# Y's part from the chunk states: one matmul per chunk for both heads, decay multiplied on VectorE

### What is the reference?

```python
proj = hidden_states @ in_proj_w.T
gate, hBC, dt = jnp.split(proj, [INTER, INTER + CONV_DIM], axis=-1)
...
Lmat = jnp.exp(segsum(A_dt))
Gm = jnp.einsum('bclhn,bcshn->bclsh', Cc, Bc)
M = Gm * Lmat.transpose(0, 2, 3, 4, 1)
Y_diag = jnp.einsum('bclsh,bcshp->bclhp', M, X)
...
sdo = jnp.exp(A_cs).transpose(0, 2, 3, 1)
Y_off = jnp.einsum('bclhn,bchpn->bclhp', Cc, prev_states) * sdo[..., None]
y = (Y_diag + Y_off).reshape(b, L, H, P) + D_res
xg = scan_out * jax.nn.silu(gate)
...
return normed @ out_proj_w.T
```

### What does the change do?

The matmuls of the diagonal part no longer share their sum in the bank with those from the chunk states. The latter now use plain C as the moving operand, take the states of both heads as one 128-column weight, and write to the bank that held the chunk states. The table csdo (decay times C) is gone. In its place a new buffer lb2 holds the cumulative sums for each channel row, is loaded by two DMAs and passed through Exp after step 7; VectorE multiplies the bank with it and adds it to y1. Loads and waits are adapted, the last block's outputs come three steps earlier, and the history of block 1 is 125 columns, not 65.

```diff
-        return (125, 65, 49, 39, 31, 27, 25, 21)[b]
+        return (125, 125, 49, 39, 31, 27, 25, 21)[b]
...
                     if b >= 1:
-                        sp.wait_ge(v_csdo, b)
+                        sp.wait_ge(v_dd, 2 * b)
                     sp.dma_start(out=lbc[:, :], in_=scr_acs[2 * b:2 * b + 2, :].rearrange("h t -> (h t)")
                                  .rearrange("(o f) -> o f", o=1).broadcast_to((128, 2048))).then_inc(d_lbc, 16)
...
+                if b < NB:
+
+                    if b >= 1:
+                        sp.wait_ge(v_ys, 2 * b)
+                    for h in range(2):
+                        sp.dma_start(out=lb2[h * 64:(h + 1) * 64, :], in_=scr_acs[2 * b + h:2 * b + h + 1, :]
+                                     .broadcast_to((64, 1024))).then_inc(d_lb2, 16)
...
                 if b > 0:
-                    pe.wait_ge(v_stt, 15 * (b - 1) + (7 if part == 0 else 15))
+                    pe.wait_ge(v_y2, 2 * (b - 1) + part + 1)
...
             def outputs(b, part):
-                pb = bank[5 + part]
+
+                pb, pb2 = bank[5 + part], bank[3 + part]
                 if part == 0:
                     pe.wait_ge(v_em, 2 * b + 2)
-                    pe.wait_ge(v_csdo, b + 1)
                     pe.wait_ge(v_xdt, 2 * b + 2)
-                pe.wait_ge(a_stb, 2 * b + part + 1)
+                    pe.wait_ge(d_c[b % 2], 16 * (b // 2 + 1))
                 if b > 0:
                     pe.wait_ge(v_y1, 2 * (b - 1) + part + 1)
                 for j in range(4):
...
                                   xdt[:, c * 128 + h * 64:c * 128 + h * 64 + 64], em[:, o:o + 128],
-                                  start=True, stop=False, skip_group_check=True)
-                    for h in range(2):
-                        o = h * 1024 + c * 128
-                        mm = pe.matmul(pb[h * 64:(h + 1) * 64, j * 128:(j + 1) * 128],
-                                       stb[:, c * 128 + h * 64:c * 128 + h * 64 + 64], csdo[:, o:o + 128],
-                                       start=False, stop=True, skip_group_check=True)
+                                  start=True, stop=True, skip_group_check=True)
+                pe.wait_ge(a_stb, 2 * b + part + 1)
+                for j in range(4):
+                    c = part * 4 + j
+                    mm = pe.matmul(pb2[:, j * 128:(j + 1) * 128], stb[:, c * 128:(c + 1) * 128],
+                                   gcb[b % 2][1][:, c * 128:(c + 1) * 128], start=True, stop=True,
+                                   skip_group_check=True)
                 mm.then_inc(t_y, 1)
...
-                    if s == 12:
+                    if s == (12 if b < 63 else 9):
                         outputs(b, 0)
-                    if s == 13:
+                    if s == (13 if b < 63 else 10):
                         outputs(b, 1)
...
             def decays(b):
                 ve.wait_ge(d_lbc, 16 * (b + 1))
                 if b > 0:
-                    ve.wait_ge(t_y, 2 * b)
                     ve.wait_ge(a_stb, 2 * b)
...
-                ve.wait_ge(a_sdo, b + 1)
-                ve.wait_ge(d_c[i], 16 * (b // 2 + 1))
-                ve.tensor_tensor(
-                    csdo[:, :].rearrange("n (h t) -> n h t", h=2), lbc[:, :].rearrange("n (h t) -> n h t", h=2),
-                    gcb[i][1][:, :].rearrange("n (o t) -> n o t", o=1).broadcast_to((128, 2, 1024)), ALU.mult
-                    ).then_inc(v_csdo, 1)
...
                                         d_sb[:, b:b + 1], bank[5 + part][:, :], ALU.mult, ALU.add).then_inc(v_y1, 1)
+                half = lb2[:, part * 512:(part + 1) * 512]
+                ve.wait_ge(a_sdo, b + 1)
+                ve.tensor_tensor(half, bank[3 + part][:, :], half, ALU.mult).then_inc(v_y2, 1)
                 ve.wait_ge(v_y1, n + 1)
+                ve.wait_ge(v_y2, n + 1)
+                ve.tensor_tensor(y1[:, :], y1[:, :], half, ALU.add).then_inc(v_ys, 1)
+                ve.wait_ge(v_ys, n + 1)
...
-                ac.activation(lbc[:, :], lbc[:, :], AF.Exp).then_inc(a_sdo, 1)
+
+            def start_decays(b):
+                ac.wait_ge(d_lb2, 32 * (b + 1))
+                ac.activation(lb2[:, :], lb2[:, :], AF.Exp).then_inc(a_sdo, 1)
...
+                    if s == 7:
+                        start_decays(b)
```

More of the change, by code:

```diff
@@ L157, in build_nc @@
         em = at("em", 2048, BF16, Z + 58912)
-        csdo = at("csdo", 2048, BF16, Z + 63008)
+        lb2 = at("lb2", 1024, F32, Z + 95776)
         stt = at("stt", 1024, F32, Z + 67104)
@@ L233, in build_nc @@
         d_g, d_c, d_b = sems("d_g", 2), sems("d_c", 2), sems("d_b", 2)
-        d_n0, d_lbc = sems("d_n0", 2), sem("d_lbc")
+        d_n0, d_lbc, d_lb2 = sems("d_n0", 2), sem("d_lbc"), sem("d_lb2")
         d_yg, d_nl = sems("d_yg", 2), sems("d_nl", 2)
@@ L247, in build_nc @@
         v_bt, v_gp, v_rt, v_pad = sem("v_bt"), sem("v_gp"), sem("v_rt"), sem("v_pad")
-        v_dd, v_xdec, v_xdt, v_stt, v_em, v_csdo = (sem("v_" + n) for n in ("dd", "xdec", "xdt", "stt", "em", "csdo"))
+        v_dd, v_xdec, v_xdt, v_stt, v_em, v_y2, v_ys = (
+            sem("v_" + n) for n in ("dd", "xdec", "xdt", "stt", "em", "y2", "ys"))
         v_y1, v_yg, v_acc, v_norm = sem("v_y1"), sem("v_yg"), sem("v_acc"), sem("v_norm")
@@ L350, in plain_bank @@
         def plain_bank(p, c):
-            return bank[{12: 0, 22: 1, 11: 3, 21: 4}[c] if p == 0 else {12: 2, 22: 3, 11: 0, 21: 4}[c]]
+            return bank[{12: 0, 22: 1, 11: 2, 21: 3}[c] if p == 0 else {12: 2, 22: 3, 11: 0, 21: 4}[c]]
         PLAIN = [(r, m, n) for m, n in ((1, 2), (2, 1), (1, 1), (2, 2)) for r in (1, 2)]
@@ L912, in plain_product @@
                         if c == 11 and begins:
-                            pe.wait_ge(v_stt, 952)
+                            pe.wait_ge(v_xdt, 128)
                         if c == 21 and begins:
-                            pe.wait_ge(v_stt, 960)
+                            pe.wait_ge(v_y2, 127)
                     elif begins:
@@ L960, in seven @@
                         elif p == 2:
-                            pe.wait_ge(v_xdt, 128)
+                            pe.wait_ge(a_ev, GA + 3)
                         elif p % 16 == 2:
@@ L970, in seven @@
                         elif p == 2:
-                            pe.wait_ge(a_ev, GA + 3)
+                            pe.wait_ge(a_ev, GA + 4)
                         elif p % 16 == 2:
@@ L980, in seven @@
                         elif p == 2:
-                            pe.wait_ge(a_ev, GA + 4)
+                            pe.wait_ge(v_y2, 128)
                         elif p % 16 != 2:
@@ L1419, in operand_sum @@
                 if ph == 0 and m == 1:
-                    ve.wait_ge(v_csdo, 64)
+                    ve.wait_ge(v_dd, 128)
                     ve.wait_ge(a_conv, 80)
```

### Where does the old version spend its time?

One profiled execution on the slowest core, in us unless ns is written; L12 is line 12 of the kernel. 1 busy time (PEld: TensorE's weight loads), 2 busy tenths in 40 slices (PEclk: granted clock), 3 DMA queues, 4 the chain that ended last, 5 costly groups with the idle time before them and its releaser, 6 DMA issues.

```text
span 3640.2 us, 59905 instructions; the slowest of 8 cores (3629.5 to 3640.2 us)
## 1 busy us (share of the span) xinstructions
PE 3481.3 (96%) x21610; PEld 1876.8 (52%) x21610; DVE 2333.0 (64%) x4218; ACT 1083.3 (30%) x1346; POOL 137.0 (4%) x260
## 2 busy tenths in 40 slices
PE   4899799999999999999999999999999999989998
PEld 4555455555555555555555555544444444434444
DVE  5555377677777777777777777763433666656665
ACT  4333233443444444444444444421111000000000
POOL 1000000000000000000000000000000000000000
PEclk8999899999999999999999999999999999999999
DMA  9477467777777776666666666665546988898885
GB/s 265 98 181 180 98 138 142 142 155 162 154 159 160 156 160 160 158 159 159 159 159 159 159 157 160 159 129 117 107 89 149 219 194 198 195 243 189 198 194 144
DMA packets 209918, 587.69 MB, mean 161 GB/s; under 512 B 23330, under 2 KB 99122, under 8 KB 167122
## 3 DMA queue, kind: packets, MB, share of 16 engines
q0 software_dynamic: 35440, 255.44, 41.4%
q1 hardware_dynamic: 163810, 303.15, 27.9%
q10 hardware_dynamic: 10368, 25.17, 2.0%
HBM read 751.96 MB, written 86.51 MB: 230 GB/s over the span
## 4 chain that ended last, share of the span: by engine, by line
PE 84%; DVE 6%; DMA 4%; ACT 2%; issue 2%; ACTq 0%; SPq 0%; DVEq 0%
PE bank L629 54%; PE bank L1008 25%; DMA xt<-x_win 2%; DMA ob<-xt_own 1%; PE bank L844 1%; DVE s L1413 1%; PE bank L815 1%; DMA lbc<-scr_acs 1%; PE bank L922 1%; PE bank L827 1%; PE bank L849 1%; ACT gst L1790 1%; DVE bst L1040 1%; ACT xh L1578 1%; DVE c L1479 1%
## 5 line engine op out<-in xcount | busy, mean ns | idle before, releaser
L629 PE MATMUL bank<-xn,wr 128*128 128x512 bf16 (+8 forms) x11936 | 2137.6, 337 | 39.9 <-ACT hbc L1591 31.7
L629 PEld LDWEIGHTS bank<-xn,wr 128*128 128x128 bf16 x11936 | 1147.5, 98 | 894.1 <-issue 61.5
L1413 DVE TENSOR_TENSOR s<-wr 128x2048 bf16<-128x2048 bf16 x90 | 109.9, 1221 | 411.6 <-PE bank L1013 209.2
L1008 PE MATMUL bank<-x,wr 128*128 128x512 bf16 x1440 | 323.0, 379 | 22.4 <-ACT c L1839 22.4
L1079 DVE SCALAR_TENSOR_TENSOR cacc<-hbc,convw_sb,cacc 128x1034 f32<-128x1034 f32 (+10 forms) x240 | 315.0, 1313 | 26.5 <-DVE cacc L1079 0.9
L1341 DVE SCALAR_TENSOR_TENSOR stt<-stt,eal,bank 128x64 f32<-128x64 f32 x896 | 211.8, 277 | 47.7 <-DVE stt L1341 0.5
L1008 PEld LDWEIGHTS bank<-x,wr 128*128 128x128 bf16 x1440 | 139.8, 98 | 195.8 <-issue 29.3
L1300 DVE TENSOR_SCALAR dd<-lbc,nacs 128x128 f32<-128x128 f32 x1024 | 206.3, 282 | 44.4 <-DMA lbc<-scr_acs 43.7
L1008 PE MATMUL bank<-px,s 128*128 128x512 bf16 x960 | 217.4, 383 | 3.8 <-DVE px L1443 3.8
L1008 PE MATMUL bank<-px,wr 128*128 128x512 bf16 x960 | 212.3, 379 | 0.2 <-DVE px L1443 0.2
L1621 ACT ACT_TABLE_LOAD x72 | 92.4, 1283 | 374.5 <-DVE cacc L1079 374.5
(11 more groups left out here) (160 smaller groups left out, 3164.4 us busy)
## 6 DMA issues: line engine op xcount, KB each, us to landing
wr<-w_in_s POOLq DMA_DIRECT2D x145, 1024.0 KB, 12.8
lbc<-scr_acs SPq DMA_DIRECT2D x64, 1024.0 KB, 13.0
wr<-w_out_s POOLq DMA_DIRECT2D x64, 1024.0 KB, 12.6
wr<-w_ffn_s POOLq DMA_DIRECT2D x32, 1024.0 KB, 11.7
xt<-x_win SPq DMA_DIRECT2D x9, 2048.0 KB, 19.8
xt<-x_oth SPq DMA_DIRECT2D x8, 2048.0 KB, 13.9
gcb<-scr_G SPq DMA_DIRECT2D x64, 256.0 KB, 4.3
gcb<-scr_C SPq DMA_DIRECT2D x64, 256.0 KB, 4.9
```

The costliest lines, as they stand in the source:

```text
L629: mm = pe.matmul(pb[:, 0:n], wr[i % 4][:, k * 128:(k + 1) * 128], xn[:, k * W + c0:k * W + c0 + n], start=(k == 0), stop=(k == 31 and extr ...
L1008: mm = pe.matmul(pb[:, :], weights[m][:, k, :], operand[p // 16][m][:, k, :], start=(k == 0 and not added), stop=(ends and k == 15), skip_ ...
L1413: ve.tensor_tensor(to, in0, in1, op).then_inc(v_s, 1)
```

### What were the times without the change?

| what | value |
| --- | --- |
| three timed runs | 3640.37, 4275.94, 4267.26 us; median 4267.26 |
| time of the profiled execution | 3641.79 us |
| its span, slowest core | 3640.2 us (all cores 3629.5 to 3640.2) |
| TensorE matmul busy | 3481.3 us, 96% |
| TensorE weight load busy | 1876.8 us, 52% |
| VectorE busy | 2333.0 us, 64% |
| ScalarE busy | 1083.3 us, 30% |
| chain that ended last: TensorE, VectorE, DMA | 84%, 6%, 4% |
| mean granted TensorE clock of the slowest core | 0.984 |

### Faster or slower?

New time over old: 1.0119, so slower.

The changed kernel is slower by 1.2%: three of its four runs took 3684.21, 3684.99 and 3685.12 us, against 3640.37 and 3642.23 us for the kernel before, a ratio of 1.0119 with a 95% interval of 1.009 to 1.0149. Executions in which a die's four cores had a lower granted clock (4129.68 us here, 4267.26 and 4275.94 before) are left out, and since every execution was of that kind in two of the experiments, the four cores of the undisturbed die are compared in those.

A forecast was written before the change was run, and what follows sets the result against it. TensorE sets the main loop's pace, VectorE having about 1.5 us to spare; a 2.4 us longer VectorE path costs about 1 us in 48 iterations, about 48 us on 3640. Predicted 3686 us, range 3640 to 3725.

The forecast's parts named there:

- a change within 2%: Whole kernel: a time within 2% of 3640 us, given a chance of 0.80; slower by over 2% had 0.18.
- Where the time is lost: Main loop: VectorE's path from the convolution to the next xdt grows, so TensorE waits in front of the second transposes.
- 1 us per iteration: Main loop: path growth of 2.4 us against 1.5 us to spare makes TensorE wait about 1 us before the second transposes.
- csdo saves nothing: VectorE ahead of the convolution: removing the 2.29 us csdo product starts the convolution only 0.3 us earlier, given the eviction wait.
- The longer path: VectorE, convolution to next xdt: product, sum and gap add 0.8 us in part 0 and 1.6 in the other, 2.4 us.
- 1.5 us to spare: VectorE beside TensorE in the main loop: xdt finished at 2007.72, the second transposes that need it started at 2009.20.
- 48 iterations: Main loop: TensorE waits in the 48 iterations with both a norm and a sum of squares behind them, about 48 us.
- TensorE gains up to 9 us: TensorE's output parts: each shrinks from 0.57 to about 0.5 us, at most 9 us over 128 parts.

### Why was the prediction right in the main, and which step failed?

The forecast was 3686 us, on a base of 3640 us. Measured were 3684 to 3685, against 3640 to 3642: slower by 1.2%, a change within 2%, to which the forecast gave its highest chance. Where the time is lost was forecast rightly. The step that failed is the number of iterations in which TensorE waits: 48 in the sum, 42 in the trace. Besides, TensorE's small gain in the output parts did not come, and the 1 us per iteration was right partly by luck.

**The main cause.** VectorE multiplies and adds in each half of a block's output (the two posts) what the matmuls did before. This product and sum stand between the convolution and xdt, the operation that must be done before TensorE's second transposes may start. The product that they replace, csdo (decay times C), stood ahead of the convolution, where VectorE waits for ScalarE's eviction of a bank anyway. So VectorE reaches xdt too late: TensorE waited for it once before, for 1.1 us, and waits 42 times after, 36.2 us in all. A product and a sum of the same size put alone into the kernel before, with none of the new loads, made it 1.0167 times as long (3706 us). Leaving the sum out of the changed kernel brought the mean of cores 0 to 3 from 3677.3 us to 3634.7. Moving the norm product ahead of the convolution in the changed kernel, with its operand loaded an iteration earlier, took the loss away too: a mean of 3637.6 us, where the kernel before had 3635.2 (3635.4 to 3637.2 on the chip of that run).

**csdo saves nothing: right.** The forecast was that its 2.29 us per block let the convolution start only 0.3 us earlier. Taken out of the kernel before, and nothing else, it left the time at 3643 us beside 3643 to 3646 us for most runs of that kernel and 3650 for one. In the changed kernel a wait of 2.19 us for the eviction stands in its place, and the convolution starts 0.17 us after the eviction where it was 0.32 before, a gain of 0.15 us.

**The longer path: 2.4 us forecast, about 2.2 measured.** From the first post to the decays (dd), the path was forecast to grow by 0.8 us in the first post and 1.6 in the second. The first grew by 0.78 (from 3.92 to 4.70), since not quite half of its added time disappears in a wait for ScalarE's square that fell from 1.56 to 0.95 us. The second, with the norm, grew by 1.39 (from 4.50 to 5.89): the sum starts 0.79 us after the product whose result it reads (1529.72 to 1530.51), where I had taken 1.0 us, as from y to yg (1530.51 to 1531.51).

**1 us per iteration: right, by errors that cancel.** The forecast set 2.4 us of longer path against 1.5 us to spare, which is 0.9, and called it about 1. It named the 0.3 us by which the convolution starts earlier but left them out of the sum; with them it would have been 0.6. In the trace only about 1.2 us were to spare: the second transposes started at 2009.04, xdt had ended at 2007.72, and the hand-over takes 0.14. So 2.17 less 0.15 less 1.18 leaves 0.84 us, and the mean wait is 0.86 (36.2 over 42). What makes it 1.0 is an estimated 0.16 us that TensorE loses besides at each wait, as its matmuls do not overlap there; the forecast had no such term. An iteration with a wait takes 31.19 us against 30.14.

**48 iterations: the step that failed.** It was 42 waits. Of each eight blocks I had counted seven as waiting, all but the one without a sum of squares on VectorE. The trace shows, as a rule, six waits in a row, 31.2 us apart (from 1513.16 to 1669.37 us, say), and then two iterations without one. In each of these two, TensorE itself has two more matmuls, which add up the squares, and needs 31.0 us instead of 30.14, before the change as after it. That is about the length of VectorE's path, so the time to spare, which the forecast took from one iteration and used for all, is nearly 0.9 us larger there. With 42 times 1.0 the loop accounts for 42 us instead of 48, and the span grew by 43.2.

**TensorE gains up to 9 us: missed, small.** An output part was to shrink from 0.57 to 0.5 us and takes 0.58: 0.35 for the four pairs of 64-column matmuls and 0.23 for the four full ones. I had priced the pairs at half of the old part, but that part already ran all its pairs at about 0.06 us each, with the rest at its beginning and end, and those are still there. The Trainium skill (TensorEngine Tiling (Array Packing), section Theoretical Speedup) gives a dimension of at most 64 a tiling factor of 2 and a speedup of up to 2x. The trace agrees, as two 64-column matmuls took 0.06 us together and one full one 0.055. So merging them into one full-width matmul could save instructions but not time.

### What carries over to other kernels?

A removed operation pays only if no wait stands between it and the next point where the critical engine needs this one; find that wait first, then add up work separately for each side of it. The time to spare differs from iteration to iteration when the critical engine's own work does (here six iterations of 30.14 us and two of 31.0): read it for each kind before multiplying. Where an engine is 64% busy and still late, look for work that can move from behind its wait to in front of it, and bring the load of that work forward too: the norm alone brought back half of the loss, the norm with an earlier load all of it. The counted idle time of the waiting engine can be less than what the waits cost: 36.2 us were counted here, and the span grew by 43.2.

### What did the runs show of the hardware?

Two dependent VectorE operations did not always start the same distance apart. From y to yg it was 1.00 us, with 0.31 idle, and from the product lb (683 ns) to the sum that reads it 0.79, both for operations of 512 float32 columns. Two operations without dependence, y and lb, started 0.66 apart (1529.06 and 1529.72). The Trainium skill (VectorE: DVE Perf Modes, section The DRAIN you can't avoid) says of chained copies that a semaphore after each costs nothing extra. This trace does not agree for an operation that waits for the one right ahead of it, which started 0.13 to 0.34 us later than the independent one.

The chain of work that ended last shows where the two dependent pairs differ. Between lb's end and the sum it has one wait instruction, and 0.10 us (1530.41 to 1530.51). Between the sum's end and yg it has four (L1376, L1377, L1379, L1380), one every 0.07 us, and 0.30 us (1531.21 to 1531.51), though only the first of them waits for the sum. So three further waits behind the one that blocks cost an estimated 0.2 us. No run put them ahead of it.

A 33.5 MB larger DMA volume (587.69 to 621.23 MB) cost nothing that could be seen: with the norm ahead and its operand loaded early, the undisturbed four cores came to a mean of 3637.6 us, against 3635.4 to 3637.2 for the kernel before on the same chip.
